# A graph layer on one core: 63 sub-blocks counted in place of 65, and GpSimd takes 15 of the 49 node tiles of the normalisation

**Profile.** One profiled execution on the slowest core, in us unless ns is written; L12 is line 12 of the kernel. 1 busy time (PEld: TensorE's weight loads), 2 busy tenths in 40 slices (PEclk: granted clock), 3 DMA queues, 4 the chain that ended last, 5 costly groups with the idle time before them and its releaser, 6 DMA issues.

```text
span 688.7 us, 22709 instructions
## 1 busy us (share of the span) xinstructions
PE 613.1 (89%) x7936; PEld 558.7 (81%) x7936; DVE 386.3 (56%) x1473; ACT 307.2 (45%) x444; POOL 463.6 (67%) x473
## 2 busy tenths in 40 slices
PE   0774899899999999989999899899899899898996
PEld 0333698788988988979889889899799799797996
DVE  7866535635555556556555664654555555745532
ACT  2993324435345444354454444444443444434430
POOL 7302777777777777777777777777777777777400
PEclk9996579999999999999999999899899999999899
DMA  9246467757565556565655655565465566655501
GB/s 242 53 159 219 133 203 219 204 166 209 177 170 175 164 178 173 158 188 164 186 161 172 187 177 155 158 178 167 134 191 172 139 190 174 175 155 167 146 2 35
DMA packets 83775, 113.28 MB, mean 164 GB/s; under 512 B 23607, under 2 KB 56223, under 8 KB 83659
## 3 DMA queue, kind: packets, MB, share of 16 engines
q1 hardware_dynamic: 61285, 65.85, 31.9%
q0 software_dynamic: 21904, 44.88, 23.8%
q10 hardware_dynamic: 470, 1.06, 0.6%
HBM read 103.75 MB, written 8.00 MB: 162 GB/s over the span
## 4 chain that ended last, share of the span: by engine, by line
PE 67%; ACT 10%; DVE 7%; issue 5%; POOL 4%; DVEq 4%; DMA 2%; ACTq 1%; SPq 0%; POOLq 0%
PE apply_ps L1034 22%; PE win_ps L1001 21%; PE count_ps L1019 11%; PE win_ps L1007 5%; ACT counts L569 4%; POOL gathered L477 4%; ACT counts L554 3%; ACT h L519 2%; PE turn_ps L945 2%; DVE counts L807 2%; DVEq L779 1%; DMA h<-x 1%; PE turn_ps L946 1%; PE turn_ps L947 1%; DVEq L807 1%
## 5 line engine op out<-in xcount | busy, mean ns | idle before, releaser
L477 POOL DMA_INDIRECT gathered<-h_table,gather_idx x455 | 443.6, 975 | 173.4 <-issue 163.8
L569 ACT CAST counts<-count_ps 128x600 f32 (+1 forms) x325 | 231.1, 711 | 351.1 <-PE count_ps L1019 338.4
L1034 PE MATMUL apply_ps<-counts,parts 128*128 128x137 bf16 (+1 forms) x3822 | 295.2, 217 | 9.2 <-ACT counts L569 3.4
L1034 PEld LDWEIGHTS apply_ps<-counts,parts 128*128 128x128 bf16 x3822 | 249.3, 102 | 35.5 <-issue 9.4
L1001 PE MATMUL win_ps<-hot,edge_rows 128*128 128x64 f32 x1560 | 261.4, 284 | 0.9 <-DVE acc L792 0.9
L1001 PEld LDWEIGHTS win_ps<-hot,edge_rows 128*128 128x128 f32 x1560 | 225.2, 201 | 4.4 <-issue 1.0
L807 DVE TENSOR_TENSOR counts<-counts,count_ps 128x50 f32 x299 | 112.5, 376 | 202.5 <-ACT counts L569 187.0
L1019 PE MATMUL count_ps<-hot_code,hot_lo 128*128 128x325 bf16 x650 | 150.7, 315 | 31.1 <-DVE counts L807 22.7
L774 DVE TENSOR_SCALAR hot_code<-iota_h,code_t 128x650 bf16<-128x650 f16 x325 | 130.8, 402 | 0.2
L1019 PEld LDWEIGHTS count_ps<-hot_code,hot_lo 128*128 128x128 bf16 x650 | 58.7, 115 | 38.0 <-issue 36.4
L773 DVE TENSOR_SCALAR hot_lo<-iota_h,lo_t 128x128 bf16<-128x128 f16 x325 | 85.4, 263 | 2.9 <-PE count_ps L1019 2.8
(11 more groups left out here) (114 smaller groups left out, 212.6 us busy)
## 6 DMA issues: line engine op xcount, KB each, us to landing
edge_rows<-edge_attr SPq DMA_DIRECT2D x156, 320.0 KB
gathered<-h_table,gather_idx POOLq DMA_INDIRECT x455
h_table<-parts SPq DMA_DIRECT2D x5, 768.0 KB
h<-x SPq DMA_DIRECT2D x4, 768.0 KB, 5.9
out<-h SPq DMA_DIRECT2D x12, 256.0 KB
h<-x SPq DMA_DIRECT2D x5, 512.0 KB, 9.8
h_table<-parts SPq DMA_DIRECT2D x1, 576.0 KB
edge_rows<-dst ACTq DMA_DIRECT2D x1, 390.0 KB
```

Source lines behind the costliest of these rows:

```text
L477: pool.indirect_dma_start(gathered[:, slot, j, :], None, h_dram, bass.IndirectOffsetOnAxis(ap=gather_idx[:, g, j:j + 1], axis=0)).then_inc ...
L569: act.copy(o.rearrange("p (a q) w -> p a q w", a=2), count_ps[:, 2 * (k % 2):2 * (k % 2) + 2, 0:HALF].rearrange("p a (q w) -> p a q w", w= ...
L1034: last = pe.matmul(apply_ps[:, 0:n], parts[:, m // PARTS, m % PARTS, :], counts[:, i % 2, m // PARTS, 0:n], start=m == 0, stop=m == NT * P ...
```

**Timings so far.**

| what | value |
|---|---|
| median of 3 runs | 688.42 us (686.86 to 689.96) |
| profiled execution, its own time | 690.5 us |
| span of the profiled execution | 688.7 us |
| PE / PEld busy | 613.1 us (89%) / 558.7 us (81%) |
| DVE / ACT / POOL busy | 386.3 us (56%) / 307.2 us (45%) / 463.6 us (67%) |
| chain that ended last | PE 67%, ACT 10%, DVE 7%, issue 5%, POOL 4% |
| gathers, L477 | 455 issues, 975 ns each, 173.4 us idle before them |
| rows of gathered sub-blocks on PE, L1007 | 2.2 us idle, released by the gather's DMA |
| first gather on POOL | 62.60 us |
| 24.0 to 38.0 us | ACT busy 13.90 us, DVE 12.72 us, POOL 5.22 us, DMA share 0.33 |
| 53.5 to 60.0 us | ACT busy 0.00 us, DVE 4.26 us, DMA share 0.93 |

**Task.**

```python
h = jnp.maximum(_layernorm(x, axis=-1), 0.0)
agg_src  = segment_sum(h[src],    dst, num_segments=6250)
agg_edge = segment_sum(edge_attr, dst, num_segments=6250)
out = x + relu(concat([h, agg_src, agg_edge], axis=1) @ W.T + b)
```

**Change tried.** The last four steps count 2 sub-blocks each, in place of 3, 2, 3, 2: 63 in all, and 93 gathered in place of 91. In the prologue POOL takes the last 3, 3, 3, 0, 3, 2, 1 tiles of the seven chunks: one multiply-add per tile, and one maximum with zero over its tiles of the chunk. ACT takes the others, and copies the second part of the chunk before ahead of the first part of the present one. SP issues the first three edge loads before it waits for the last chunk.

```diff
+POOL_SHARE = (3, 3, 3, 0, 3, 2, 1)
+POOL_IDS_AT = 3
-COUNTED = tuple(3 - i % 2 for i in range(STEPS))
+EVEN_FROM = STEPS - 4
+COUNTED = tuple(3 - i % 2 if i < EVEN_FROM else 2 for i in range(STEPS))
...
             for c in range(NCH):
-                sp.wait_ge(parts_ready, c + 1)
                 if c == NCH - 1:
                     sp.wait_ge(ids_t, 6)
                     for n in range(FIRST_EDGES):
                         load_edges(n)
+                sp.wait_ge(parts_ready, c + 1)
...
+            def scale_tiles(c):
+                t0, t1 = pool_tiles(c)
+                pool.wait_ge(scale_ready, c + 1)
+                for t in range(t0, t1):
+                    last = pool.tensor_scalar(h[:, t, :], h[:, t, :], rstd[:, t:t + 1], shift[:, t:t + 1], ALU.mult, ALU.add)
+                last.then_inc(pool_scaled, 1)
+                pool.wait_ge(pool_scaled, pool_chunks(c))
+                pool.tensor_scalar(h[:, t0:t1, :], h[:, t0:t1, :], 0.0, None, ALU.max).then_inc(pool_h_ready, 1)
+            for c in range(POOL_IDS_AT):
+                scale_tiles(c)
             pool.wait_ge(dst_rel, 1)
             pool.wait_ge(falls_ready, 1)
...
+            for c in range(POOL_IDS_AT + 1, NCH):
+                scale_tiles(c)
...
                 act.wait_ge(scale_ready, c + 1)
-                for t in range(*CHUNKS[c]):
+                for t in range(CHUNKS[c][0], pool_tiles(c)[0]):
                     last = act.activation(h[:, t, :], h[:, t, :], ACT.Relu, bias=shift[:, t:t + 1], scale=rstd[:, t:t + 1])
                 last.then_inc(h_ready, 1)
-                act.wait_ge(h_ready, c + 1)
-                act.copy(parts[:, slice(*CHUNKS[c]), 0, :], h[:, slice(*CHUNKS[c]), :]).then_inc(hi_ready, 1)
                 if c == 0:
                     copy_wt()
                 else:
                     second_part(c - 1)
+                act.wait_ge(h_ready, c + 1)
+                act.wait_ge(pool_h_ready, pool_chunks(c))
+                act.copy(parts[:, slice(*CHUNKS[c]), 0, :], h[:, slice(*CHUNKS[c]), :]).then_inc(hi_ready, 1)
```

More of the change, by code:

```diff
@@ L39 @@
 NCH = len(CHUNKS)
+POOL_SHARE = (3, 3, 3, 0, 3, 2, 1)
+POOL_IDS_AT = 3
+assert len(POOL_SHARE) == NCH and all((n == 0) == (c == POOL_IDS_AT) for c, n in enumerate(POOL_SHARE))
 CH = max(t1 - t0 for t0, t1 in CHUNKS)
@@ L196, in gnn_program, with pool_tiles, pool_chunks @@
         turn_ps = ctx.enter_context(nc.psum_tensor("turn_ps", [P, 512], FP32))
+        def pool_tiles(c):
+            return CHUNKS[c][1] - POOL_SHARE[c], CHUNKS[c][1]
+        def pool_chunks(c):
+            return sum(n > 0 for n in POOL_SHARE[:c + 1])
         def rest(c):
@@ L217, in gnn_program @@
         group_done, group_read, out_ready, stored = (sem(n) for n in ("group_done", "group_read", "out_ready", "stored"))
+        pool_scaled, pool_h_ready = sem("pool_scaled"), sem("pool_h_ready")
         h_stored = sem("h_stored")
@@ L661, in far_steps @@
                 link(dve.tensor_tensor(offs, tiles, tiles[:, :, 0:1].to_broadcast([1, STEPS, SPS * J]), ALU.subtract))
-                for k, n in enumerate(TILES):
-                    if k < 2:
-                        dve.tensor_scalar(offs_far[:, 0, k::2], offs[:, k::2, n - 1], float(NC[n] - CW - SLACK), None, ALU.subtract)
+                for k, steps in ((0, slice(0, EVEN_FROM, 2)), (1, slice(1, EVEN_FROM, 2)), (EVEN_FROM, slice(EVEN_FROM, STEPS))):
+                    n = TILES[k]
+                    dve.tensor_scalar(offs_far[:, 0, steps], offs[:, steps, n - 1], float(NC[n] - CW - SLACK), None, ALU.subtract)
                 dve.scalar_tensor_tensor(out=offs_far[:, 2, :], in0=iota_i[0:1, 0:STEPS], scalar=float(STEP_NODES), in1=packed[:, :, 0],
```

**Outcome.** New time over old: 0.9937, so faster.

The kernel takes 684.56 us in the median (682.51 to 686.34, 6 runs) beside 688.88 us before (686.86 to 690.51, 6 runs): a ratio of 0.9937, 95% interval 0.9911 to 0.9964, about 4.3 us faster. The forecast was 676 us; the time lies above its range.

What follows compares the result with a forecast made beforehand. The prediction took ACT in the prologue, with DVE next, and PE at the end to bound the kernel; 688.4 - 4 (prologue) - 8.5 (swap) = 676 us, near POOL's floor, range 670 to 682.

Steps and rivals of the forecast that it cites:

- 4 us from the prologue: Prologue: taking 15 tiles off ACT removes 6.0 us; 4 us counted, and the gathers start earlier by the same.
- the swap at the end: Last steps on PE: two swaps of counted for gathered sub-blocks, 1.75 us each, plus narrower apply, give 8.5 us.
- DVE becomes the next limit: Prologue, 24 to 38 us: with ACT relieved, DVE, busy 12.72 us there, limits next.
- some 13 us for all: Prologue: POOL's new work for the 15 tiles, some 13 us in total.
- way to a slower kernel: Prologue: POOL's new instructions hold DVE, growth some 9 us, late gathers, about 694 us; slower by over 0.5% 0.04.
- the gathers would just keep up: End: last rows there at 655 us, PE wants them at 657; nothing or a microsecond or two comes back.
- The floor that POOL sets: End: POOL's gather stream, last gather issued by about 657 us before the prologue's 4 us; 676 lies near this floor.

**Why the prediction was wrong.**

**The sum.** Forecast were 4 us from the prologue and 8.5 us from the swap at the end, 676 us. Measured apart, the counts alone gave 7.3 us (ratio 0.9894) and the prologue alone cost 3.1 us (ratio 1.0045); together 4.2 us, and the whole change gained 4.3. The main cause of the measured gain is the narrower work of the last four steps, and the main cause of the miss is the prologue, which cost 3.1 us where 4 were to be saved.

**The step that failed: that with 15 tiles off ACT, DVE becomes the next limit, the prologue shortens by 4 us and the gathers start as much earlier.** The 4 us was not worked out: in the stretch that the forecast names, ACT's 13.90 and DVE's 12.72 us leave little over 1 us between them. ACT did lose its work: from 24 to 38 us it was busy 11.43 us in place of 13.90. But the next limit was neither DVE (busy 9.69 us there, in place of 12.72, and idle for 4.10 us while it waited for PE) nor any full engine. The change also moved the second-part copy of the chunk before ahead of the first-part copy of the present chunk, a line of the diff that the forecast passed over. Before, PE took the residue of a chunk (what its first part leaves over) while ACT worked on the next chunk's tiles and its first part. Now ACT waits for the residue (1.94 us at 22.66 us, 6.2 us in all in the prologue, against no such wait before) and only then hands PE the next first part, so copy, residue, copy form one loop of about 6 us a chunk (first parts at 17.54, 23.56 and 29.72 us, against 17.53, 22.46 and 27.73 before). That this order costs is shown: with the 63 counts, the order of before for ACT and no tiles on POOL the kernel took 680.78 us (ratio to before 0.9897, 0.9874 to 0.9920), and with the new order and nothing else changed 686.25 us (0.9956, 0.9934 to 0.9979), about 4.1 us by the ratios. In the whole change, putting the old order back brought 684.56 down to 682.70 us (in separate runs, ratios 0.9937 and 0.9903, whose intervals overlap) and the first gather from 66.07 to 63.69 us. That the order costs as much with the tiles on POOL is thus likely, and not shown by the time.

**The 15 tiles on POOL bring nothing that shows.** With ACT's old order they leave the time at 682.70 us (0.9871 to 0.9936), against 680.78 us (0.9874 to 0.9920) without them. There ACT, with 6.0 us of work less by the forecast's count, waited 3.7 us for POOL's maxima and 1.7 us for DVE. POOL takes 3.1 to 5.0 us for three tiles and their maximum, where the forecast had some 13 us for all and POOL needed 17.7 (11.6 for the multiply-adds, 6.1 for the maxima). With the old order they also push a later addition of POOL's into DVE's shift of the fourth chunk (a small instruction that ACT's tiles wait for), which then lasts 2.50 us, until that addition ends. This was the mechanism that the forecast named as its way to a slower kernel, at 694 us. That price was not worked out either: by the forecast's own figures the last rows would be there at 659 + 9 = 668 us, and the kernel before ended 19 us after PE took them, which makes 687. In the change as made it hardly acts: the longest of the seven shifts is 0.42 us, and DVE reaches the fourth chunk's shift, at 32.82 us, only after POOL's addition has ended at 32.09. With the old order and that hold taken away the flag (on which the engines enter the main loop) came at 52.02 us in place of 53.83, so the prologue then is shorter, but the kernel still took 681.62 us.

**The swap at the end: right, 8.5 forecast and 7.3 measured (4.5 to 10.0 by the interval).** Twice, five counts of 0.44 us each went for 15 row matmuls of 0.45 us together, and the apply narrowed by 42 columns. PE was busy 608.8 and 613.1 us in the two kernels with 65 counted sub-blocks and 599.9 to 603.0 us in the six with 63, some 9 us less. The forecast said that the gathers would just keep up, and put a possible loss at a microsecond or two; with the counts alone PE waited 3.5 us for them from 560 us on, in a kernel whose gathers started 1.1 us later than before.

**The floor that POOL sets: right, and it makes the miss larger.** With 93 gathered sub-blocks the end follows POOL's stream: in six kernels with 63 counted the span ended 41.7 to 43.2 us after the 450th gather, the last of the first sub-block of the last step. The forecast had the last gather issued at 657 us less 4 us of the prologue; the stream started 3.5 us later instead, and the last was issued at 661.1. Its landing, estimated at some 2 us, took 2.56 us where PE waited for it after the change. The forecast tried only the very last rows: after the change PE waited for earlier ones, 5.2 us in three waits, the last at 644.06 us, and took the last rows at 665.38 without a wait. A later start of the stream so moves the end by about as much, give or take the 2.8 us by which the six streams differ (572.7 to 575.5 us from the first gather to the 450th). The other way it was not seen: the earliest first gather, 61.78 us, went with 681.62 us, and one at 63.49 with 680.78.

**What to carry to other kernels.**

When an engine is relieved, follow the order of what it still does: a copy that waits for another engine, put ahead of the copy that feeds that engine, closes a loop whose length no share of busy time shows. Read a diff for lines that only move; here such a move cost about as much as the work taken off should have brought. And when a change spends another engine's slack, ask when that engine starts: once its stream sets the end, a late start of the stream is paid at the end.

**What the runs showed of the hardware.**

- A gather of 128 rows costs POOL 0.95 us and 0.30 us until the next, in every kernel; with the longer ones, about one in seven, a stream of 449 needs 1.275 to 1.282 us each. Up to the 450th, no pause was longer than 0.49 us.
- The residue of a chunk of eight tiles took 4.12 us after the change in a stretch with a mean granted clock of 0.59 (part of it at 1.2 GHz, the lower of the two levels, the rest at 2.4) and 2.42 us in one at 1.00; PE had stood idle ahead of them for 2.04 and 0.50 us. The granted clock does not account for all of it: the first residue took 3.89 us at 1.00, after 7.53 us of idleness. The five residues of eight tiles took 16.8 us together after the change and 16.7 us before, so the residues did not become longer, whatever the clock; what is new is that ACT waits for them.
- After the branch into the main loop PE's first count came, in all eight traces, 1.5 to 1.7 us after the end of a 16 KB packet of the code queue q8 (its kind in the trace is "instruction"): packet to 58.26 and count at 59.98 us before, to 62.69 (two packets) and 64.35 after, to 59.21 and 60.86 with the old order and tiles. After the change DVE's work ahead of that count on the chain of waits had ended 2.56 us before it. That q8 feeds PE is inferred, and the cost wasn't measured by itself. The Trainium skill ("Runtime: NRT & Kernel Launch", section "Instruction fetch mechanics") says that a taken branch whose target is not in the loaded window of code waits for a DMA to fetch it; these numbers fit that, if q8 is PE's queue.
